# Row factors six taps in advance, another order on TensorE, and one more pair sum on GpSimd

### Which function is being tuned?

```python
v = (q @ W_value + b_value)                      # q: x as (B, 1024, 64)
off = (q @ W_off + b_off)                        # (B, Nq, 8, 1, 4, 2)
attn = softmax(q @ W_attn + b_attn)              # over the 4 points
ix = (ref_x + off_x / W) * W - 0.5               # iy likewise
# bilinear sampling of v at (ix, iy), zero outside, times attn, summed over points
out = sampled @ W_out + b_out + q
s = sign(out + move0_bias)
y = conv3x3(s, mean|w| * sign(w))                # padding 1
y = (y - mean) * gamma / sqrt(var + 1e-5) + beta + out + move1_bias
result = where(y >= 0, y, a * y) + move2_bias
```

### What does the change do?

VectorE makes the row factors and first weights of rows 1 to 7 back to back, after taps 1, 3, 6, 10, 14, 18 and 22; before, row n+1's factor came after tap 4n and its weight after tap 4n + 1. On TensorE the lower half's x positions stand behind spread 1 instead of spread 0, both carries of x one spread later, and the projections of rows 0, 3 and 4 at other places. GpSimd makes taps 6 and 7 ahead of the sum of row 0. In the last row the products of taps 28 and 29 are now summed on GpSimd and projected once.

```diff
--- before.py
+++ after.py
@@ -34,7 +34,7 @@
 TAP0 = -2
 
 ROWS = YH * TAPS
-SUMMED = range(ROWS - 1)
+SUMMED = range(ROWS)
 DVE_COLUMNS = [2] + [1] * (ROWS - 1)
 GPSIMD_LINES = (0, 1)
 ORDER = (1, 0, 2, 3)
@@ -325,10 +325,15 @@
         def units_of(n):
 
             first = TAPS * n
-            if n in SUMMED:
-                return [("tap", first + 2), ("tap", first + 3), ("sum", n)]
-            return [("tap", t) for t in range(first, first + TAPS)]
-
+            if n == ROWS - 1:
+                return [("tap", first + 2), ("sum", n), ("tap", first + 3)]
+            return [("tap", first + 2), ("tap", first + 3), ("sum", n)]
+
+        UNITS_AFTER = {6: [("tap", 2), ("tap", 3)], 7: [("sum", 0)], 17: [("tap", 15), ("sum", 3)], 18: [], 20: [],
+                       21: [("tap", 18), ("tap", 19)]}
+        for n in range(2, ROWS):
+            for column in range(3):
+                UNITS_AFTER.setdefault(TAPS * n + column, units_of(n - 1)[column:column + 1])
         UNITS = [unit for n in range(ROWS) for unit in units_of(n)]
         UPPER_UNITS = sum(len(units_of(n)) for n in range(TAPS))
 
@@ -503,22 +508,19 @@
             offsets(1, 1)
             for t in range(NT * YH):
                 spread(t)
-                if t == 0:
+                if t == 1:
                     pe.wait_ge(s_sub, 2)
                     base_positions(1, 0)
                     offsets(1, 0)
                 if t == 3:
                     pe.wait_ge(s_u, 4)
                     values(1)
-                if t == TAPS:
+                if t == TAPS + 1:
                     carry_x(0)
-                if t == NT + 3:
+                if t == NT + 4:
                     carry_x(1)
-                n, column = divmod(t, TAPS)
-                if n == 1 and column == 1:
-                    project(units_of(0)[0])
-                if n and column < 3 and t != TAPS:
-                    project(units_of(n - 1)[column])
+                for unit in UNITS_AFTER.get(t, []):
+                    project(unit)
                 if t == 2 * TAPS + 1:
                     pe.wait_ge(s_ay, TAPS)
                     turn(1)
@@ -526,8 +528,7 @@
                     pe.wait_ge(s_ov, 4)
                     pe.wait_ge(s_ay, ROWS)
                     pe.matmul(ps_flag[0:1, 0:4], ones[:, 0:1], over_sum[:], start=True, stop=True).then_inc(s_fps, 1)
-                if t >= NT * YH - 2:
-                    project(("tap", t - 2))
+            project(UNITS[-3])
             project(UNITS[-2])
             pe.wait_ge(s_f1, 1)
             pe.wait_ge(s_wc, 2)
@@ -748,13 +749,18 @@
             weight(3)
             for n in range(ROWS - 1):
                 weight(TAPS * (n + 1) + 1)
-                pair_sum(n)
+                if n:
+                    pair_sum(n)
                 weight(TAPS * (n + 1) + 2)
                 weight(TAPS * (n + 1) + 3)
+                if n == 0:
+                    pair_sum(0)
                 if n == 0:
                     pool.wait_ge(s_rec, 2)
                     pool.tensor_tensor(grouped(prob[:, 1, :]), grouped(ex[:, 1, :]), spread_points(lrec[:, 1, :]),
                                        ALU.mult).then_inc(s_prob, 1)
+
+            pair_sum(ROWS - 1)
 
             pool.wait_ge(s_shift, 3)
             for n in GPSIMD_LINES:
@@ -851,15 +857,15 @@
             weight(0)
             softmax_max(1)
             weight(1)
+            ROW_AFTER = [1, 3, 6, 10, 14, 18, 22]
             for t in range(NT * YH):
                 product(t)
-                n, column = divmod(t, TAPS)
-                if column == 0 and n + 1 < ROWS:
-                    if n == 0:
-                        softmax_sub(1)
-                    attend(n + 1)
-                if column == 1 and n + 1 < ROWS:
-                    weight(TAPS * (n + 1))
+                if t == 0:
+                    softmax_sub(1)
+                if t in ROW_AFTER:
+                    n = ROW_AFTER.index(t) + 1
+                    attend(n)
+                    weight(TAPS * n)
                 if t == 5:
                     softmax_sum(1)
                 if t == 6:
```

### Where does the old version spend its time?

How to read it: one execution, slowest core, us unless ns; L and a number is a source line. 1 busy time by engine, 2 the same in 40 slices (tenths; PEclk the granted TensorE clock), 3 DMA queues, 4 the chain that set the end, 5 groups by cost and what they waited for, 6 DMA issues and landing times.

```text
span 104.6 us, 1605 instructions
## 1 busy us (share of the span) xinstructions
PE 83.1 (79%) x606; PEld 31.8 (30%) x606; DVE 69.0 (66%) x89; ACT 46.0 (44%) x73; POOL 53.3 (51%) x41
## 2 busy tenths in 40 slices
PE   6999795596679978699998799997999999951000
PEld 5463360120124413233332144331333224421000
DVE  1405969609565996389889719897876505566990
ACT  3103999803730893660599830632200027002970
POOL 7930000540992079999599895399993000000500
PEclk9999999669999999999999999999999999999655
DMA  3994000000000000000000000000000000000055
GB/s 79 214 387 189 0 0 0 6 0 0 0 0 0 0 0 6 0 0 0 0 3 0 9 0 0 0 0 0 3 6 0 0 0 6 0 0 3 0 187 215
DMA packets 2169, 3.43 MB, mean 33 GB/s; under 512 B 368, under 2 KB 880, under 8 KB 2160
## 3 DMA queue, kind: packets, MB, share of 16 engines
q1 hardware_dynamic: 1872, 2.89, 8.3%
q10 hardware_dynamic: 288, 0.43, 1.4%
HBM read 2.27 MB, written 1.05 MB: 32 GB/s over the span
## 4 chain that ended last, share of the span: by engine, by line
PE 58%; ACT 16%; POOL 12%; issue 6%; DVE 5%; ACTq 1%; POOLq 0%; DVEq 0%
PE banks L415 20%; PE banks L435 16%; PE banks L464 8%; POOL sum L745 7%; POOL ap L737 5%; PE banks L428 4%; ACT tab L598 3%; ACT hat L603 3%; PE banks L482 3%; ACT u L591 2%; PE banks L388 2%; ACT prod L716 2%; PE banks L374 2%; PE banks L380 2%; ACT prod L718 1%
## 5 line engine op out<-in xcount | busy, mean ns | idle before, releaser
L831 DVE TENSOR_TENSOR prod<-banks,vpad 128x1024 f32<-128x1024 f32 (+1 forms) x33 | 38.5, 1185 | 17.1 <-PE banks L415 17.1
L737 POOL TENSOR_TENSOR ap<-ays,hat 128x512 f32<-128x512 f32 x23 | 29.0, 1284 | 21.7 <-ACT ays L610 18.8
L415 PE MATMUL banks<-ap,cst 64*64 64x512 f32 x184 | 27.8, 597 | 4.0 <-POOL ap L737 3.4
L435 PE MATMUL banks<-prod,wo 64*64 64x512 f32 x144 | 20.3, 592 | 0.0
L745 POOL TENSOR_TENSOR sum<-prod 128x1024 f32<-128x1024 f32 x7 | 16.6, 2377 | 0.0
L610 ACT ACTIVATE ays<-banks 128x512 f32<-128x512 f32 x8 | 4.8, 595 | 25.8 <-DVE a L816 25.8
L415 PEld LDWEIGHTS banks<-ap,cst 64*64 64x64 f32 x184 | 7.4, 132 | 17.5 <-POOL ap L737 8.9
L415 PE MATMUL banks<-a,cst 64*64 64x512 f32 x72 | 10.8, 623 | 0.3 <-DVE a L816 0.3
L764 POOL TENSOR_SCALAR prod<-prod,prm,st 128x512 f32<-128x512 f32 x2 | 1.5, 774 | 18.0 <-ACT st L710 18.0
L435 PEld LDWEIGHTS banks<-prod,wo 64*64 64x64 f32 x144 | 6.4, 133 | 8.9 <-issue 8.7
L598 ACT ACTIVATE tab<-u,cst 128x1024 f32<-128x1024 f32 x8 | 8.9, 1139 | 0.2
(11 more groups left out here) (80 smaller groups left out, 81.4 us busy)
## 6 DMA issues: line engine op xcount, KB each, us to landing
out_dram<-prod SPq DMA_DIRECT2D x4, 256.0 KB, 2.1
xs<-x_dram SPq DMA_DIRECT2D x3, 256.0 KB, 5.0
wcf<-w_conv_dram SPq DMA_DIRECT2D x1, 288.0 KB, 5.3
wab<-w_abs_dram SPq DMA_DIRECT2D x1, 288.0 KB, 5.1
xs<-x_dram ACTq DMA_DIRECT2D x1, 256.0 KB, 4.3
cst<-const_dram SPq DMA_DIRECT2D x1, 227.0 KB, 5.0
win<-w_in_dram ACTq DMA_DIRECT2D x1, 160.0 KB, 2.6
cst<-const_dram SPq DMA_DIRECT2D x1, 128.0 KB, 5.2
```

The costliest lines, as they stand in the source:

```text
L415: mm = pe.matmul(ps_w[t % 2][rows_out, g, :], sel_of(g)[rows_in, rows_out], weights_at(t)[rows_in], start=True, stop=True)
L435: mm = pe.matmul(ps_out[g][rows_out], wo[rows_in, rows_in], source[rows_in, g, :], start=False, stop=last, skip_group_check=True)
L737: pool.tensor_tensor(ap[:, j % RAP, :], ays[:, t // TAPS % RY, :], hat[:, yh, 0, kx, :], ALU.mult).then_inc(s_ap, 1)
L831: nc.vector.tensor_tensor(by_half_row(prod[:, t % PR, g, :]), by_half_row(ps_w[t % 2][:, g, :]), v_window(g, yh, ky, kx), ALU.mult).then_i ...
```

### How fast was the old version?

| | before |
|---|---|
| median of 3 runs (lowest, highest) | 106.04 us (105.6, 106.84) |
| profiled execution: its time, its span | 106.35 us, 104.6 us |
| mean granted clock of TensorE over the span | 0.951 |
| busy: PE, DVE, ACT, POOL | 83.1, 69.0, 46.0, 53.3 us |

### What was predicted before the run?

In the tap stage TensorE, GpSimd and VectorE carry nearly equal loads (6.0 to 6.2 us a row), so none bounds it alone; the rest is waiting. 4.0 + 1.7 + 0.9 = 6.6 us off 106.0 gives 99.4 us, range 97.2 to 102.0.

### Did it help?

Run time went down by 4.8%.

| | before | changed |
|---|---|---|
| median (lowest, highest) | 106.1 us (105.6, 106.84) | 101.16 us (100.83, 101.27) |
| ratio, with its 95% interval | | 0.9524 [0.9463, 0.9585] |
| profiled execution: its time, its span | 106.35 us, 104.6 us | 101.12 us, 99.2 us |
| mean granted clock | 0.951 | 0.96 |

What follows compares the result with a forecast made beforehand.

Steps and rivals of the forecast that it cites:

- The start: Start of tap stage: spread 1 ahead of the positions, product 1 near 19.4 us, GpSimd's weight near 34.3; 4.0 us gained.
- I count 1.7 of the 4.0 us: Later tap stage: GpSimd's pauses of 1.11 and 2.91 us reach nearly full TensorE only in part; 1.7 us gained.
- the forecast's own way to the slower side: VectorE's factor and weight, 1.3 us before a product, delay TensorE's spread at seven rows (9 us): near 108; slower 0.03.
- The end: End of tap stage: one projection fewer, 0.86 us; GpSimd's extra sum (2.4 us) fits in the last two spreads' time.

### Why was the prediction right, but for one step?

The time came out in the range, 1.8 us above the point. Most of the 4.9 us gained is made in the first quarter of the tap stage.

**The start: right in its order, and the main cause.** The forecast was that moving the lower half's x positions behind spread 1 frees spread 1 and product 1 from a wait for VectorE's subtraction, product 1 at 19.4 us, GpSimd's second row at 22.5, tap 9's weight 4.0 us earlier. The trace has 19.26, 22.51 and 4.63 us. With that one place put back alone the kernel took 105.41 us against 101.16, and in the traces it is 4.2 of the 5.3 us gained from the first spread to the last block of projections (67.20 us before, 61.92 changed, 66.12 with the place put back). By itself in the kernel before the move gained only 2.6 us (103.9 against 106.46; 3.2 us in the traces). About 1 us more needs the other new orders, most visibly spread 5 ahead of a carry of x that waits 0.64 us for ScalarE: with the old order product 5 came 1.7 us later. So the parts help each other and their shares don't simply add.

**What the forecast did not name: the clock.** Before, TensorE's granted clock fell to 0.50 of full speed, 1.2 GHz, in the stretch of 20 to 22 us, after it had stood still for 1.95 us (in this row of the kernel before, the granted clock stands third from the end):

```profile
20.00:22.00 2.00, 2.00 (x9) 0.39 (x12) 0.26 (x1) 0.42 (x1) 2.00 (x2) 0.50 0.04 8
```

Changed, its longest wait there is 0.69 us and the clock stays at 1.00, 2.4 GHz. With the start put back and TensorE given eight useless matmuls in the wait, the clock stayed up, and the stretch from the first spread to the last block of projections fell from 66.12 to 64.56 us, where the changed kernel has 61.92. From the x positions to product 1 the same work took 3.95 us in the kernel before and 2.48 us with the clock kept up. So of the start's 4.2 us 1.56 are the clock and 2.64 the order. That the forecast's 4.0 us for the start came out is in part luck: it read the late product 1 of the kernel before as queueing alone. The share of the clock rests on single traces; in the medians it is 1.3 us (105.41 against 104.12), and the fastest executions of these two kernels are alike (103.67 and 103.76 us), so it need not be paid in every execution. The order's share is in the times as well: even the fastest execution with the start put back lies 2.4 us above the slowest as changed. The Trainium skill says in "TensorE: Matmul & The Clock Gate", Part 1, that throttled is the default and activity releases the throttle; by that rule matmuls that nobody reads keep the clock, and the trace agrees (granted 1.00 against 0.50).

**The step that failed: "I count 1.7 of the 4.0 us"** for GpSimd's removed pauses and the early copies. The pauses for copies did go, but between tap 9 and the last projections the changed kernel gained nothing: 5.31 us earlier at the end less 4.63 at tap 9 less 0.86 for the projection is -0.18 us. A row factor and its weight back to back hold VectorE for 1.3 us just before a product, and TensorE then waits for that product: 0.52, 0.52, 0.64 and 0.51 us in four rows, 2.2 us, where before it waited 1.7 us for GpSimd and ScalarE. That is the forecast's own way to the slower side, real but four waits of half a microsecond instead of seven of 1.3.

Two runs part the lead from the way it was made. With factors and weights put back to their old places, all else changed, the kernel took 99.97 us: the lead of six taps, made back to back, *costs* 1.2 us. With the lead kept, but the weight one product after the factor in rows 4 to 7, it took 99.11 us, 2.05 us better than as changed, and three of the four waits were gone. That is also 0.86 us better than without the lead, so what costs is the pair back to back and not the lead. From the spread of tap 10 to the last projections TensorE needs 39.75 us as changed, 38.97 without the lead and 37.56 with the weight apart: the lead gives 1.4 us there, and the pair back to back takes 2.2. How much of the 1.4 us is GpSimd's pauses is not shown: without the lead it stood still 3.9 us for the copied factor, and TensorE shows one wait for it, of 0.39 us.

**The end: right.** 0.9 us was forecast for one projection fewer; with the last row's sum put back, the time rose 1.04 us (0.87 between the traces), and TensorE never waited for the sum on GpSimd.

In short 4.0 + 1.7 + 0.9 was forecast and 4.6 - 0.2 + 0.9 = 5.3 us read in the traces, 4.9 us between the medians. What the order on GpSimd (taps 6 and 7 ahead of row 0's sum) and the second carry's place are worth was not tried by themselves.

### What carries over to other kernels?

An in-order engine that waits holds all that is queued behind: ask of every wait what ready work stands behind it, and try to move the wait one step back. Here that one move carried 4.2 of 5.3 us. Where engines are loaded alike, a lead given to one is paid for on the engine that makes it: put the instructions that make it between its products, not back to back (2.05 us here). Check in the trace that the pauses you remove are felt by the engine at the end of the chain.

### What did the runs show of the hardware that was not expected?

A wait of 1.95 us on TensorE, which had been busy before, was followed by half clock in the two traces that have it (the kernel before, and the changed kernel with the start put back); a wait of 0.69 us at the same place was not. But a wait as long, a few microseconds later, was not followed by it either, with the start put back and TensorE kept busy:

```profile
26.75 1.09 PE L401 MATMUL banks<-xs,win 64*64 64x512 f32 x8 [1.94 <-ACT u L599]
...
26.00:28.00 2.00, 1.25 (x12) 0.51 (x16) 1.97 (x4) 1.25 (x4) 2.00 (x2) 1.00 0.00 0
```

The granted clock is 1.00 there and behind it, and so it is after the same wait of 1.94 us with the start put back alone. So the length of a wait does not decide by itself, and the runs don't show what does. At the lower clock the matmuls of the x offsets took 1.98 us instead of 1.08, and spread 1, which the lower clock covers only in part, 1.43 instead of 1.09.

A carry of x takes twice as long as a spread or projection of equal size. In the chain of waits of the changed kernel, a carry and the spread behind it:

```profile
56.64 1.72 PE banks L433 x8
58.36 0.86 PE banks L420 x8
```

A spread's four matmuls use the four combinations of input and output halves, the carry's only two of them, twice each. The Trainium skill, "TensorEngine Tiling (Array Packing)", Tiling Modes, has four 64x64 tiles that can work in parallel, each tied to its partitions. The rows fit that (1.72 is twice 0.86), but no run here changed the carry.
